# Edge attention with TensorE's spread of head 1 and GpSimd's additions, and routed layers ranked from logits with the first blocks' products in halves

## The chip, the cores and the metric

The kernel runs on one core of one Trainium2 chip. The metric is device time in microseconds (us) of one execution. The kernel before takes 929.78 us, the median of three runs (929.60 to 930.07).

## The reference

A matrix of 625 nodes by 256 features, `x`, goes through four layers. Each layer adds a graph network and then a mixture of experts, both applied to a layer norm of `x`:

```python
x = x + _L0_gnn_ref(_layernorm(x), ...)   # mean over neighbours
x = x + _L0_ffn_ref(_layernorm(x)[None], ...)  # causal attention, then top 2 of 8 experts
x = x + _L1_gnn_ref(_layernorm(x), ...)   # network on each edge, gates
x = x + _L1_ffn_ref(_layernorm(x)[None], ...)  # top 2 of 8 experts
x = x + _L2_gnn_ref(_layernorm(x), ...)   # edge attention, 8 heads
x = x + _L2_ffn_ref(_layernorm(x)[None], ...)  # top 2 of 8 experts, computed densely
x = x + _L3_gnn_ref(_layernorm(x), ...)   # graph U-Net
x = x + _L3_ffn_ref(_layernorm(x)[None], ...)  # top 1 of 8 experts
```

The edge attention of layer 2 over 10,000 edges, with 8 heads of 32 features:

```python
e = s_u[src] + s_v[dst]                  # s_u = x @ W_u.T + b_u, s_v = x @ W_v.T
e = jnp.where(e >= 0, e, 0.2 * e)
m = jax.ops.segment_max(e, dst, num_segments=n_nodes)
e_exp = jnp.exp(e - m[dst])
probs = e_exp / jax.ops.segment_sum(e_exp, dst, num_segments=n_nodes)[dst]
msg = x.reshape(n_nodes, head_dim, num_heads)[src] * probs[:, None, :]
out = jax.ops.segment_sum(msg, dst, num_segments=n_nodes).reshape(n_nodes, dim)
```

A router ranks eight logits of each node; layers 0 and 3 weigh the chosen experts by the softmax over all eight (layer 0 then divides by the sum of its two), layer 1 by a softmax over the two chosen logits.

## The kernel before, in words

The kernel is one program. Each of the five engines has its own list of instructions, written out by hand in the order in which the engine runs them, and the lists meet only through counting semaphores. TensorE writes PSUM banks; VectorE and ScalarE take turns in emptying them. The 625 nodes are five tiles of 125 rows. Where TensorE would wait, it is often given filler: `stay_busy` (line 452, products at line 455) multiplies the identity by itself into a bank that is not read.

**Routed layers (0, 1 and 3).** VectorE's `routing` (lines 1618 to 1749) takes the logits, subtracts the largest (lines 1637 and 1638) and asks ScalarE for the exponential. In layers 0 and 3 it waits for it, sums it, divides, and ranks the resulting probabilities by an 8 by 8 comparison (lines 1649 to 1652); layer 1 ranks the logits themselves. The ranks give `chosen`, from which TensorE's `places` (line 789) counts how many nodes each expert has, behind filler. VectorE then forms the first blocks by a product rather than by a gather (one block in layer 0, two in layer 1), the `slots`, and TensorE's `slot_table` (line 804) turns these into row numbers. With the row numbers GpSimd's `exchange` gathers rows of later blocks from memory (line 2796), four blocks ahead, and scatters results. Behind the row numbers VectorE forms the weights of the experts.

The experts run on blocks of 128 slots. In layer 0 a block is: the rows turned (`turn_rows`, line 825), the up products (`up`, line 840, 44 instructions), silu on ScalarE and the product with the second half on VectorE, the down product (`down`, line 864, 12 instructions at line 871). TensorE runs the up product of block i, the turn of block i+1, the down product of block i-1. Around the start the order is: up 0, filler, down 0, turn 1, up 1, turn 2, up 2, turn 3, down 1. SP loads the wide and narrow weights of block i+2 (lines 2974 to 2988) when the up or down product of block i has freed the buffer. Layer 1 is alike, with 16 up and 8 down instructions a block (lines 987 and 998): up 0, up 1, filler, down 0, down 1, turn 2, up 2, turn 3, up 3, turn 4, down 2; its weights have seven buffers.

**Layer 2, edge attention.** All 8 heads are done densely, as 625 by 625 scores, weighted by a matrix `AT` that counts the edges. A step is one head and one tile of destination nodes, 40 in all. For each head, a row of `uvT` (the source scores) is spread to 125 partitions: head 0 by TensorE, twice (lines 1046 to 1061, once for VectorE, and once behind `emptied()` for ScalarE), the others by ScalarE (`spread`, line 2592, row L2597) from `u_wide`, which SP loads through memory (lines 2923 to 2930). VectorE takes a masked maximum of each step (line 2070) and from five of them the shift of a head (2078, 2080). Then, step by step: ScalarE's `rise` (2599), GpSimd's addition of `raw` (2841), ScalarE's `exponential` (2612; the two share the engine's lines 2610 and 2618), five transposes on TensorE (`turn`, 1065, line 1073), VectorE's product with the counts (`count_edges`, 2083, line 2089), and for each two steps one output of 20 products on TensorE (`output`, 1076, line 1088). Every eight steps ScalarE copies the output sums (2621, line 2627), TensorE turns them back (`turn_output`, line 1098), and VectorE divides them by the softmax's sum and adds them to `X` (`add_sums`, 2092 to 2107). The order on TensorE is

```python
for i in range(steps):
    turn(i)
    if i >= 2 and i % 2 == 0:
        output(i // 2 - 1)
    if i >= 11 and i % 8 == 3:
        turn_output(i // 8 - 1, 0, range(4))
```

Behind the last sums comes the layer norm for the experts: VectorE's five statistics (line 1427), GpSimd's power (`rstd`, line 2748), VectorE's normalised tiles (1433), and TensorE's `transposes` of them with 23 filler products ahead. SP's load of the third expert waits for the last sums (`gat_taken`).

**Layer 3.** `layer3_moe` turns five tiles of hidden activations (lines 1261 to 1282, 40 transposes at line 1273), which ScalarE copies and SP stores for the gathers; behind them `places`, then the slot table. ScalarE computes the router's exponential ahead of these copies.

## Time and profile before

| | |
|---|---|
| median of three runs | 929.78 us |
| the profiled execution's own time | 929.73 us |
| its span in the trace | 927.9 us |
| TensorE products, busy | 860.1 us (93%) |
| VectorE | 436.2 us (47%) |
| ScalarE | 282.4 us (30%) |
| GpSimd | 178.7 us (19%) |
| mean granted TensorE clock | 0.985 |
| moved by DMA | 120.49 MB, 130 GB/s |

The time of a run holds a little more than the span, which goes from the first to the last instruction that the profiler saw. In the rows below PE is TensorE, PEld its loading of weights, DVE VectorE, ACT ScalarE, POOL GpSimd, SP the engine that issues most DMAs. A name such as L871 is a line of the kernel; where one helper writes an instruction, its line stands for all who call it. The granted clock is a share of the full 2.4 GHz. A timeline row gives the start, the length, the engine, the line, the operation, what it writes and reads, how many instructions it groups, and in brackets how long the engine had been idle and what it waited for last.

### The profile page before, as it was taken

To read this page: it belongs to the slowest core of one execution; us is meant where nothing else is said; L and a number is where in the kernel's file an instruction comes from. 1 tells how busy PE (TensorE), PEld (TensorE's weight loads), DVE (VectorE), ACT (ScalarE), POOL (GpSimd) and SP (SyncE) were. 2 spreads that over 40 slices of the span, in tenths; PEclk is the share of its full clock that TensorE was granted. 3 is DMA by queue.
4 is the path that set the end of the run, shared out by engine and by line. 5 is a ranking of instruction groups with operands and counts; after the bars stand their busy time and mean duration, and the time that the engine had idled before them with its cause. 6 is when DMAs were issued, how large, how long until landed. Compare 5 with 4: busy or idle time off the path is not lost.

```text
span 927.9 us, 15512 instructions
## 1 busy us (share of the span) xinstructions
PE 860.1 (93%) x5657; PEld 691.2 (74%) x5657; DVE 436.2 (47%) x1410; ACT 282.4 (30%) x629; POOL 178.7 (19%) x181
## 2 busy tenths in 40 slices
PE   6999998899999999899987779999999999999896
PEld 4786656799999877688966668787787755666765
DVE  7889655522222331642357986522436143440623
ACT  4221552222222114233336983333211112115210
POOL 3001000222221200035425873000100300000230
PEclk9999999999999999999997999999999999999999
DMA  8403002398995603249542000254200100312695
GB/s 296 166 2 96 1 1 56 103 332 318 325 329 213 237 1 137 56 137 314 181 152 96 1 2 1 76 196 147 91 1 1 35 0 1 137 43 94 223 382 214
DMA packets 28151, 120.49 MB, mean 130 GB/s; under 512 B 5539, under 2 KB 10175, under 8 KB 20275
## 3 DMA queue, kind: packets, MB, share of 16 engines
q1 hardware_dynamic: 22514, 104.47, 31.9%
q0 software_dynamic: 5280, 14.95, 4.6%
q8 instruction: 44, 0.72, 0.3%
q14 instruction: 28, 0.22, 0.1%
q10 hardware_dynamic: 285, 0.13, 0.1%
HBM read 106.18 MB, written 13.36 MB: 129 GB/s over the span
## 4 chain that ended last, share of the span: by engine, by line
PE 75%; DVE 14%; issue 4%; ACT 3%; DMA 2%; POOL 1%; DVEq 1%; SPq 0%; POOLq 0%; ACTq 0%
PE PS L856 8%; PE PS L489 6%; PE PS L871 5%; PE PS L923 4%; PE PS L501 4%; PE PS L575 4%; PE PS L907 4%; PE PS L663 3%; PE PS L1316 3%; PE PS L455 3%; PE PS L987 3%; PE PS L998 3%; PE PS L947 2%; PE PS L759 2%; PE PS L472 2%
## 5 line engine op out<-in xcount | busy, mean ns | idle before, releaser
L455 PE MATMUL PS<-const 128*128 128x128 f32 x678 | 88.1, 283 | 5.5 <-DVE X L1412 2.2
L455 PEld LDWEIGHTS PS<-const 128*128 128x128 f32 x678 | 82.1, 196 | 11.4 <-issue 4.1
L856 PE MATMUL PS<-HT,ring 128*128 128x128 f32 x680 | 79.1, 275 | 3.3 <-DVE HT L1575 1.7
L856 PEld LDWEIGHTS PS<-HT,ring 128*128 128x128 f32 x680 | 78.4, 192 | 4.6 <-issue 3.9
L2803 POOL DMA_INDIRECT slot_rows<-ST,route x41 | 41.4, 1010 | 148.9 <-ACT ST L2522 96.0
L2748 POOL TENSOR_TENSOR col<-col,power 125x4 f32<-125x4 f32 (+2 forms) x13 | 11.9, 919 | 292.2 <-DVE col L1405 212.5
L2841 POOL TENSOR_TENSOR arena<-arena,ring 125x625 f32<-125x625 f32 x40 | 55.7, 1419 | 28.0 <-ACT arena L2610 24.2
L1987 DVE TENSOR_TENSOR HT<-HT,PS 128x256 f32<-128x256 f32 (+1 forms) x51 | 19.1, 376 | 88.7 <-ACT HT L2511 70.5
L871 PE MATMUL PS<-ring,HT 128*128 128x256 f32 x204 | 46.8, 380 | 0.0
L1799 DVE TENSOR_SCALAR HT<-MB 125x628 bf16<-125x628 f16 x106 | 40.0, 377 | 10.0 <-PE PS L663 5.8
L663 PE MATMUL PS<-HT 125*128 125x126 bf16 x530 | 39.0, 230 | 3.5 <-DVE HT L1800 3.4
L2796 POOL DMA_INDIRECT arena<-flat_rows,route x31 | 32.0, 1032 | 48.8 <-DVE route L1730 40.0
L1088 PE MATMUL PS<-w,HT 125*64 125x125 f32 x400 | 28.6, 294 | 13.4 <-DVE w L2089 13.4
L871 PEld LDWEIGHTS PS<-ring,HT 128*128 128x128 f32 x204 | 37.5, 190 | 4.6 <-issue 0.2
L2511 ACT ACTIVATE HT<-PS 128x256 f32<-128x256 f32 (+1 forms) x51 | 17.8, 349 | 71.1 <-PE PS L856 55.0
L663 PEld LDWEIGHTS PS<-HT 125*128 125x128 bf16 x530 | 32.6, 103 | 9.2 <-DVE HT L1800 8.0
L1761 DVE SCALAR_TENSOR_TENSOR X<-PS,comb,X 125x256 f32<-125x256 f32 x40 | 17.0, 478 | 43.1 <-PE PS L575 42.6
L1088 PEld LDWEIGHTS PS<-w,HT 125*64 125x64 f32 x400 | 23.6, 148 | 17.2 <-DVE w L2089 17.1
L2089 DVE TENSOR_TENSOR w<-PS,AT 125x625 f32<-125x625 f32 x40 | 31.8, 805 | 9.2 <-PE PS L1073 9.2
L907 PE MATMUL PS<-XT,ring 128*128 128x250 f32 (+1 forms) x128 | 35.1, 426 | 0.9 <-ACTq L2548 0.9
L575 PE MATMUL PS<-ring,HT 128*125 128x256 f32 x160 | 35.8, 379 | 0.0
L1073 PE MATMUL PS<-const,arena 125*125 125x125 f32 x200 | 31.8, 305 | 3.3 <-DVE w L2089 3.0
(482 smaller groups left out, 1668.4 us busy)
## 6 DMA issues: line engine op xcount, KB each, us to landing
ring<-in_experts SPq DMA_DIRECT2D x17, 1386.0 KB, 6.6
ring<-in_experts SPq DMA_DIRECT2D x17, 768.0 KB, 6.5
ring<-in_experts SPq DMA_DIRECT2D x11, 1026.0 KB, 7.5
arena<-in_experts SPq DMA_DIRECT2D x10, 1024.0 KB, 10.6
ring<-in_experts SPq DMA_DIRECT2D x7, 1024.0 KB, 8.8
arena<-in_experts SPq DMA_DIRECT2D x6, 1026.0 KB, 8.4
arena<-in_gnn SPq DMA_DIRECT2D x5, 1024.0 KB, 5.7
ring<-in_experts SPq DMA_DIRECT2D x8, 513.0 KB, 3.7
```

What stands on the lines that cost most here:

```text
L455: pe.matmul(PS[:, bank, at:at + 128], ident, ident, start=True, stop=True)
L489: mm = pe.matmul(PS[0:c, bank, 0:D], src_t[:, k, c0:c0 + c], wr_[:, k, :], start=(k == 0), stop=(k == KD - 1))
L501: mm = pe.matmul(PS[0:c, bank, 0:D + 1], adj[0:sc, s, c0:c0 + c], XWE[0:sc, s, :], start=(s == 0), stop=(s == len(ts) - 1))
L575: mm = pe.matmul(PS[0:TP, 5 + t // 2, (t % 2) * D:(t % 2 + 1) * D], hid[:, k, t * TP:(t + 1) * TP], w2[:, k, :], start=(k == 0), stop=(k = ...
L663: mm = pe.matmul(PS[:, base + m // 2, 0:4 * PAIR].rearrange("p (r n) -> p r n", r=2)[:, :, at:at + WIN], src_hot[w % 2][:, q, m * TP:m * T ...
L856: mm = pe.matmul(PS[:, bank, at:at + SLOTS], both[:, j, k, m * 128:(m + 1) * 128], xs[0][i % 2][:, k, :], start=(k == 0), stop=(k == KD - 1))
L871: mm = pe.matmul(PS[:, 5 + i % 2, 0:D], gated[i % 2][:, k, :], w2_[:, k, :], start=(k == 0), stop=(k == M0 - 1))
L907: mm = pe.matmul(PS[:, ch % 4, 0:c], w1_[:, k, m * 128:(m + 1) * 128], xt_of[L][:, k, c0:c0 + c], start=(k == 0), stop=(k == KD - 1))
L1088: mm = pe.matmul(PS[64 * half:64 * half + 64, b % 2, at:at + TP], XH[:, s, h * 64:(h + 1) * 64], weighted[:, i % 4, s, :], start=(s == 0), ...
L1799: dve.tensor_scalar(src_hot[w % 2][:, q, :], iota16, srcf[:, j], None, ALU.is_equal)
L2803: pool.indirect_dma_start(slot_rows[L], bass.IndirectOffsetOnAxis(to_row[:, i:i + 1], 0), ys[L][:, b, :], None, bounds_check=2 * N + BLOCK ...
L2841: pool.tensor_tensor(bent[:, i % 3, :], rising[:, i % 3, :], raw[h % 2][:, t, :], ALU.add).then_inc(bent_ready, 1)
```

## The change

In the routing the ranks come from the logits in all three layers. The largest logit and the subtraction move behind `chosen`, the wait for the exponential, and with it the sum, the reciprocal and the product, move behind the row numbers. `places` has 9 and 8 filler products instead of 13 and 9. In layer 0 block 1's rows are turned ahead of block 0's down product, which is cut in two; its second half runs behind block 1's up product and block 2's turn. In layer 1 the same is done with block 1's down product and block 2's turn and up product.

In the edge attention the spreads stream all 128 rows of `uvT`'s memory, zero outside the 40 that are filled, and the second spread of head 0 needs no wait. TensorE spreads head 1 ahead of `turn(1)`, in place of ScalarE. Filler stands before the first turns and turn 31. An output is issued behind the turn that follows the one it had been issued behind. VectorE writes the divided sums of the first four batches to a buffer (ROOT), and GpSimd adds them to `X`, behind its own steps 18, 26, 34 and 39. The layer norm behind it is split three tiles and two, with the first three tiles' statistics ahead of the last sums, and its transposes have 17 filler products instead of 23. In layer 3 `places` goes ahead of the last tile's transposes, and ScalarE's router work behind its copies.

```diff
@@ routing
             def places(L):
...
-                stay_busy(bank, {0: 13, 1: 9, 3: 0}[L])
+                stay_busy(bank, {0: 9, 1: 8, 3: 0}[L])
...
-                link(dve.tensor_reduce(s5[0], lg, AX.X, ALU.max))
-                dve.tensor_tensor(ev, lg, wide(s5[0]), ALU.subtract).then_inc(logit_ready, 1)
-                if L != 1:
-                    dve.wait_ge(exp_ready, L + 1)
-                    link(dve.tensor_reduce(s5[1], ev, AX.X, ALU.add))
-                    link(dve.reciprocal(s5[2], s5[1]))
-                    link(dve.tensor_tensor(pr, ev, wide(s5[2]), ALU.mult))
-                by, weight = (lg, ev) if L == 1 else (pr, pr)
+                weight = ev if L == 1 else pr
...
-                other = by.unsqueeze(2).broadcast_to([TP, NT, NX, NX])
-                own = by.unsqueeze(3).broadcast_to([TP, NT, NX, NX])
+                other = lg.unsqueeze(2).broadcast_to([TP, NT, NX, NX])
+                own = lg.unsqueeze(3).broadcast_to([TP, NT, NX, NX])
...
                 dve.tensor_scalar(chosen[:, 0:NT, :], rank, K - 0.5, None, ALU.is_lt).then_inc(chosen_ready, 1)
+                link(dve.tensor_reduce(s5[0], lg, AX.X, ALU.max))
+                dve.tensor_tensor(ev, lg, wide(s5[0]), ALU.subtract).then_inc(logit_ready, 1)
...
                                          ALU.add).then_inc(rows_ready, 1)
-                if L == 1:
-                    dve.wait_ge(exp_ready, L + 1)
+                dve.wait_ge(exp_ready, L + 1)
+                if L != 1:
+                    link(dve.tensor_reduce(s5[1], ev, AX.X, ALU.add))
+                    link(dve.reciprocal(s5[2], s5[1]))
+                    link(dve.tensor_tensor(pr, ev, wide(s5[2]), ALU.mult))
@@ TensorE, layer 0
-                stay_busy(7, 6)
-                down(0)
+                stay_busy(7, 4)
                 turn_rows(0, 1)
+                down(0, 0, M0 // 2)
                 for i in range(1, BLOCKS[0] + 1):
                     if i < BLOCKS[0]:
                         up(i)
                     if i + 1 < BLOCKS[0]:
                         turn_rows(0, i + 1)
-                    if i > 1:
-                        down(i - 1)
+                    down(i - 1, M0 // 2 if i == 1 else 0)
@@ TensorE, edge attention
-                    mm = pe.matmul(PF[0:TP, 1024 + c0:1024 + c1], ident[0:NX, 0:1].broadcast_to([NX, TP]), uvT[0:NX, c0:c1],
+                    mm = pe.matmul(PF[0:TP, 1024 + c0:1024 + c1], ident[:, 0:1].broadcast_to([128, TP]), uv_all[:, c0:c1],
                                    start=True, stop=True)
...
+                def spread(h, at):
+
+                    for c0, c1 in ((0, 512), (512, N)):
+                        mm = pe.matmul(PF[0:TP, at + c0:at + c1], ident[:, h:h + 1].broadcast_to([128, TP]), uv_all[:, c0:c1],
+                                       start=True, stop=True)
+                    mm.then_inc(u_full, 1)
+
+                spread(0, 0)
                 emptied()
-                pe.wait_ge(act_free, n["a"])
-                for c0, c1 in ((0, 512), (512, N)):
-                    mm = pe.matmul(PF[0:TP, c0:c1], ident[0:NX, 0:1].broadcast_to([NX, TP]), uvT[0:NX, c0:c1],
-                                   start=True, stop=True)
-                mm.then_inc(u_full, 1)
...
-                stay_busy(4, 10)
+                stay_busy(4, 12)
+                idle_products = {1: 2, 2: 4, 3: 5, 31: 2}
...
+                    stay_busy(pt, idle_products.get(i, 0))
                     pe.wait_ge(gat_exp, i + 1)
...
                 for i in range(steps):
+                    if i == 1:
+                        pe.wait_ge(shift_ready, 2)
+                        spread(1, 1024)
                     turn(i)
-                    if i >= 2 and i % 2 == 0:
+                    if 3 <= i < steps - 1 and i % 2 == 1:
+                        output((i - 3) // 2)
+                    if i == steps - 2:
                         output(i // 2 - 1)
...
-                transposes(XN, busy=23)
+                transposes(XN, busy=17)
@@ TensorE and ScalarE, layer 3
                 for t in range(NT):
+                    if t == NT - 1:
+                        places(3)
                     turn_hidden(t)
-                places(3)
...
-                gating(3)
                 for t in range(NT):
                     take_hidden(t)
+                gating(3)
@@ VectorE, edge attention
-                        add_sums(i // 8 - 1, 0, 8).then_inc(gat_y, 1)
+                        b = i // 8 - 1
+                        if b >= 2:
+                            dve.wait_ge(gat_taken, b - 1)
+                        normalise(b, 0, 8, normalised[b % 2])[1].then_inc(gat_y, 1)
                 count_edges(steps - 1)
+                dve.wait_ge(gat_taken, 4)
                 dve.wait_ge(gat_turned, 5)
-                add_sums(4, 0, 6)
+                link(add_sums(4, 0, 6))
+                for t in range(3):
+                    ins = dve.bn_stats(stats[:, t, :], X[:, t, :])
+                link(ins)
+                variance(0, 3)
                 dve.wait_ge(gat_turned, 6)
                 ins = add_sums(4, 6, 8)
                 ins.then_inc(gat_taken, 1)
-                dve.wait_ge(gat_taken, 1)
+                dve.wait_ge(gat_taken, 5)
+                for t in range(3, NT):
+                    ins = dve.bn_stats(stats[:, t, :], X[:, t, :])
+                link(ins)
...
-                layer_norm(X, XN, True)
+                layer_norm(X, XN, True, measured=True, split=3)
@@ ScalarE, edge attention
                 for i in range(NX * NT):
-                    if i == 2:
-                        spread(1)
@@ GpSimd, edge attention
+            pool.memset(uv_all, 0.0)
             pool.memset(wuv, 0.0).then_inc(wuv_ready, 1)
...
                 pool.tensor_tensor(bent[:, i % 3, :], rising[:, i % 3, :], raw[h % 2][:, t, :], ALU.add).then_inc(bent_ready, 1)
+                if i in (18, 26, 34, NX * NT - 1):
+                    b = i // 8 - 2 if i < NX * NT - 1 else 3
+                    pool.wait_ge(gat_y, b + 1)
+                    for x, j, n_t in runs_of_tiles(b, 0, 8):
+                        ins = pool.tensor_tensor(x, x, normalised[b % 2][:, j:j + n_t], ALU.add)
+                    ins.then_inc(gat_taken, 1)
...
-            rstd()
+            rstd_parts(3)
```

## Rows read from the trace of the kernel before

**Rows 1.** Windows of edge attention: stretch, busy PE, PEld, DVE, ACT, POOL, PEclk, DMA, GB/s

```profile
488.00:490.00 2.00, 1.56 (x2) 0.82 (x3) 1.86 (x10) 0.00 (x0) 0.00 (x0) 0.56 0.19 68
...
556.00:558.00 2.00, 2.00 (x14) 1.83 (x10) 0.77 (x1) 0.72 (x2) 1.59 (x2) 0.63 0.00 0
```

**Rows 2.** Timeline of layer 0's routing, VectorE and GpSimd

```profile
156.82 0.20 DVE L1637 TENSOR_REDUCE col<-gate 125x5 f32<-125x40 f32 x1
...
158.24 0.49 DVE L1649 TENSOR_TENSOR scratch<-gate 125x320 f32<-125x320 f32 x1
...
170.98 1.30 POOL L2796 DMA_INDIRECT arena<-flat_rows,route  x1 [19.35 <-DVE route L1730]
```

**Rows 3.** Timeline of layer 0's first blocks, TensorE

```profile
172.40 1.50 PE L455 MATMUL PS<-const 128*128 128x128 f32 x12
173.93 2.83 PE L871 MATMUL PS<-ring,HT 128*128 128x256 f32 x12
...
177.72 4.70 PE L856 MATMUL PS<-HT,ring 128*128 128x128 f32 x40 [0.75 <-issue]
...
184.82 4.70 PE L856 MATMUL PS<-HT,ring 128*128 128x128 f32 x40 [1.74 <-DVE HT L1575]
```

**Rows 4.** DMA issues around 171 us, us to landing; and all gathers of line 2796

```profile
arena<-flat_rows,route POOLq DMA_INDIRECT x1, 3.1
...
DMA to landing us min/median/max: 2.8/5.4/11.3
```

**Rows 5.** Timeline of layer 1's routing and first blocks, VectorE and TensorE

```profile
387.10 0.20 DVE L1637 TENSOR_REDUCE col<-gate 125x5 f32<-125x40 f32 x1
...
387.45 0.49 DVE L1649 TENSOR_TENSOR scratch<-gate 125x320 f32<-125x320 f32 x1
...
403.83 3.62 PE L998 MATMUL PS<-ring,HT 128*128 128x256 f32 x16
...
408.54 2.02 PE L987 MATMUL PS<-HT,ring 128*128 128x128 f32 x16 [0.87 <-issue]
```

**Rows 6.** Timeline of the edge attention's start, three engines

```profile
488.44 2.43 PE L1059 MATMUL PS<-HT,const 8*125 8x512 f32 x4 [0.63 <-issue]
...
490.91 2.13 ACT L2610 ACTIVATE arena<-PS,gate 125x625 f32<-125x625 f32 x3 [4.52 <-PE PS L1059]
...
496.96 0.81 DVE L2070 CUSTOM_DVE_ANT_0 ring<-PS,MB 125x625 f32<-125x625 f32 x1 [4.59 <-ACT PS L2597]
```

**Rows 7.** Timeline of the edge attention's middle, VectorE

```profile
523.46 0.69 DVE L2105 TENSOR_TENSOR X<-X,PS 125x160 f32<-125x160 f32 x2
...
542.72 0.81 DVE L2089 TENSOR_TENSOR w<-PS,AT 125x625 f32<-125x625 f32 x1 [1.40 <-PE PS L1073]
```

**Rows 8.** Costliest groups, GpSimd's additions: busy, mean ns of one, idle before, its end

```profile
L2841 POOL TENSOR_TENSOR arena<-arena,ring 125x625 f32<-125x625 f32 x40 | 55.7, 1419 | 28.0 <-ACT arena L2610 24.2
```

**Rows 9.** Timeline of the edge attention's end, TensorE

```profile
554.90 1.29 PE L1088 MATMUL PS<-w,HT 125*64 125x125 f32 x20 [2.19 <-DVE w L2089]
...
558.17 2.13 PE L1088 MATMUL PS<-w,HT 125*64 125x125 f32 x20
560.23 1.35 PE L1073 MATMUL PS<-const,arena 125*125 125x125 f32 x10
...
571.05 1.29 PE L1088 MATMUL PS<-w,HT 125*64 125x125 f32 x20 [0.46 <-DVE w L2089]
```

**Rows 10.** Timeline behind the last sums, VectorE

```profile
573.13 0.16 DVE L2096 TENSOR_SCALAR gate<-PS 125x2 f32<-125x2 f32 x1 [0.84 <-PE PS L1098]
...
574.10 1.73 DVE L1427 BATCH_NORM_STATS2 col<-X 125x6 f32<-125x256 f32 x5
...
577.88 1.70 DVE L1433 TENSOR_SCALAR XN<-X,col 125x256 f32<-125x256 f32 x5 [1.36 <-POOL col L2748]
```

**Rows 11.** Timeline of layer 3's routing, TensorE

```profile
856.64 4.80 PE L1273 MATMUL PS<-const,HT 128*125 128x128 f32 x40
...
861.27 0.19 PE L795 MATMUL PS<-MB,route 125*125 125x48 bf16 x1
```

More of the change, by code:

```diff
@@ L291, in build @@
         XH = view(HT, 0, TP, NT, NX * 64)
-        uvT = HT[0:40, 3900:3900 + N]
+        uv_all = HT[:, 3900:3900 + N]
+        uvT = uv_all[0:40]
         wuv = view(HT, 4540, 128, KD, 40)
@@ L303, in build, with runs_of_tiles @@
         wn = col[:, 244:247]
+        normalised = [ROOT[:, b, :].rearrange("p (j c) -> p j c", c=32) for b in range(2)]
+        def runs_of_tiles(b, j0, j1):
+            x, j, runs = X[:, :, :].rearrange("p t (c h) -> p h t c", h=NX), j0, []
+            while j < j1:
+                h, t = divmod(8 * b + j, NT)
+                n_t = min(NT - t, j1 - j)
+                runs.append((x[:, h, t:t + n_t], j, n_t))
+                j += n_t
+            return runs
         no_edge = col[:, 240:241]
@@ L862, in up, with down @@
                         mm.then_inc(pair_full, 1)
-                def down(i):
+                def down(i, k0=0, k1=M0):
                     w2_ = ring[:, i % 2, WIDE0:SLOT0].rearrange("p (k n) -> p k n", k=M0)
@@ L869, in down @@
                         pe.wait_ge(ys_taken, BASE[0] + i - 1)
-                    for k in range(M0):
+                    for k in range(k0, k1):
                         mm = pe.matmul(PS[:, 5 + i % 2, 0:D], gated[i % 2][:, k, :], w2_[:, k, :],
                                        start=(k == 0), stop=(k == M0 - 1))
-                    mm.then_inc(ys_full, 1)
+                    if k1 == M0:
+                        mm.then_inc(ys_full, 1)
                 stay_busy(3, 5)
@@ L990, in up, with down @@
                             mm.then_inc(act1_full, 1)
-                def down(i):
+                def down(i, k0=0, k1=M1):
                     w2_ = expert1[i % 7][:, KD * HID1:KD * HID1 + M1 * D].rearrange("p (k n) -> p k n", k=M1)
@@ L996, in down @@
                         pe.wait_ge(ys_taken, BASE[1] + i - 1)
-                    for k in range(M1):
+                    for k in range(k0, k1):
                         mm = pe.matmul(PS[:, 5 + i % 2, 0:D], acted1[i % 2][:, k, :], w2_[:, k, :],
                                        start=(k == 0), stop=(k == M1 - 1))
-                    mm.then_inc(ys_full, 1)
+                    if k1 == M1:
+                        mm.then_inc(ys_full, 1)
                 stay_busy(3, 5)
@@ L1010, in layer1_moe @@
                 down(0)
-                down(1)
                 turn_rows(1, PICKED[1])
+                down(1, 0, M1 // 2)
                 for i in range(PICKED[1], BLOCKS[1] + 1):
@@ L1017, in layer1_moe @@
                         turn_rows(1, i + 1)
-                    if i > PICKED[1]:
-                        down(i - 1)
+                    down(i - 1, M1 // 2 if i == PICKED[1] else 0)
                 pe.wait_ge(ys_taken, BASE[1] + BLOCKS[1])
@@ L1419, in add_and_measure, with layer_norm @@
                 link(ins)
-            def layer_norm(src, dst, signal, measured=False, times=1.0, plus=1e-5):
+            def layer_norm(src, dst, signal, measured=False, times=1.0, plus=1e-5, split=NT - 1):
                 mv = col[:, 64:64 + NT * 2].rearrange("p (t s) -> p t s", t=NT)
                 if measured:
-                    variance(NT - 1, NT, times, plus)
+                    variance(split, NT, times, plus)
                 else:
@@ L1430, in layer_norm @@
                 for t in range(NT):
-                    if t == 0 or measured and t == NT - 1:
+                    if t == 0 or measured and t == split:
                         dve.wait_ge(rstd_ready, n["norm"] - (measured and t == 0))
@@ L2097, in add_sums @@
                     link(dve.reciprocal(rden, den))
-                    link(dve.tensor_tensor(y[:, j0:j1, 0:32], y[:, j0:j1, 0:32],
-                                           rden.unsqueeze(2).broadcast_to([TP, j1 - j0, 32]), ALU.mult))
-                    xs = X[:, :, :].rearrange("p t (c h) -> p h t c", h=NX)
-                    j = j0
-                    while j < j1:
-                        h, t = divmod(8 * b + j, NT)
-                        n_t = min(NT - t, j1 - j)
-                        ins = dve.tensor_tensor(xs[:, h, t:t + n_t], xs[:, h, t:t + n_t], y[:, j:j + n_t, 0:32], ALU.add)
-                        j += n_t
+                    if dst is None:
+                        dst = y[:, j0:j1, 0:32]
+                    return dst, dve.tensor_tensor(dst, y[:, j0:j1, 0:32], rden.unsqueeze(2).broadcast_to([TP, j1 - j0, 32]),
+                                                  ALU.mult)
+                def add_sums(b, j0, j1):
+                    y, ins = normalise(b, j0, j1)
+                    link(ins)
+                    for x, j, n_t in runs_of_tiles(b, j0, j1):
+                        ins = dve.tensor_tensor(x, x, y[:, j - j0:j - j0 + n_t], ALU.add)
                     return ins
@@ L2748, in rstd, with rstd_parts @@
                 pool.tensor_tensor(col[:, 8 + t0:8 + t1], col[:, t0:t1], power[:, t0:t1], ALU.pow).then_inc(rstd_ready, 1)
-            def rstd_parts():
-                rstd(0, NT - 1)
-                rstd(NT - 1, NT)
+            def rstd_parts(split=NT - 1):
+                rstd(0, split)
+                rstd(split, NT)
             def bias_to_x(bias, normed):
```

9 lines of the change are left out of this document (5 added, 4 removed).

## The prediction

> **What bounds the kernel now.** I read the page first: TensorE is busy almost throughout and leads the chain of waits, so a stage gains only where that engine idles, runs at half clock or has to issue its products in a poor order. I then read the windows of the edge attention (layer 2, about 486 to 578 us) for the granted clock. In two of them it is near half of full speed, that is at 1.2 instead of 2.4 GHz [rows 1]. The timelines of the changed stages follow, stage by stage. What to see in each: in layers 0 and 1 a chain of short VectorE steps before the first expert block, and then holes on TensorE around the first blocks [rows 2, 3, 5]; in the edge attention a late start, a middle in which VectorE is full, and an end in which TensorE's order sets the pace [rows 6 to 10].
>
> The sum is made against the profiled execution, 929.73 us, which is 0.05 below the median of 929.78.
>
> **Layer 0.** Ranking from logits takes max, subtraction, ScalarE's exponential, sum, reciprocal and product off the path to the ranks: the step at 158.24 can start at 156.82, so 1.42 is gained [rows 2]. Max and subtraction now run while TensorE forms the places. Sum, reciprocal and product (about 0.23 each, 0.7) return in front of the weights, behind the row numbers; VectorE then starts on the first block 0.7 earlier instead of 1.42, and still ahead of ScalarE's last silu piece of that block, so nothing waits for them. The filler falls from 13 to 9 products with the path, and costs nothing.
>
> Then the order: before, the down product of block 0 (12 instructions, 2.83) ran whole, then block 1's rows were turned, and TensorE idled 0.75 before block 1's up product and 1.74 before block 2's [rows 3]. Now the turn comes first and one half (1.4) stands in each hole. That closes 0.75 and 1.4 of 1.74: 2.15. What can take it back is the gather of block 1, which now has no down product in front of it. It was issued at 170.98 [rows 2] and landed 3.1 later [rows 4]; 1.42 earlier that is 172.7. TensorE reaches the turn at about 172.0 (filler start 172.40 less 1.42, plus 8 of the 12 instructions of 1.50 [rows 3]) and waits 0.7. The down product used to start at 173.93, less 1.42 is 172.5, so only about 0.3 is lost. Bounds: at the median landing of 5.4 [rows 4] it is 2.3 more. I take 3.1 because that is this very gather. SP's next weight loads hang on the up and down products: the narrow load of block 2 waits for the second half, now behind block 1's up product, yet that still ends sooner than before and the weights are wanted two blocks later. **Layer 0: 1.42 + 2.15 - 0.3 = 3.2**, from 0.9 to 3.6.
>
> **Layer 1** ranked from logits already; only max and subtraction leave the path, 387.45 - 387.10 = 0.35 [rows 5]. Two down products took 3.62, and the hole of 0.87 before the third up product stands a second time before the fourth; a half is 0.9 and fills each. That is 0.35 + 1.74 less 0.2 for the gather, which lands after 3.1 here too, and 0.4 because later gathers share a busy DMA. SP's load of the ninth block waits for the second down product, which now ends some 2.6 later, but its weights are wanted six blocks on. **1.5**, from -0.5 (median landing) to 2.0.
>
> **Edge attention, start.** The spread of head 0 took 2.43 after a hole of 0.63 [rows 6], most of it at half clock [rows 1]. Now it follows the transposes directly and streams 128 rows of which 40 are filled. If the clock holds, it costs half, 1.2, and ends at 487.8 + 1.2 = 489.0; ScalarE's first rise then starts 1.8 before 490.91. Behind it: rise 0.7 (three took 2.13 [rows 6]), GpSimd's addition 1.42 [rows 8], exponential like a rise 0.7, turn 0.7 (half of ten instructions' 1.35 [rows 9]) and TensorE's spread of head 1 at 1.2, in place of ScalarE's, which stood behind two exponentials: 4.7, with hand-overs 5.0, so 494.0. VectorE's masked maximum of head 1 waited for it until 496.96, idle for 4.59 [rows 6]. **3.0**; 0 if the clock stays low, as the twelve filler products and the turn then stand in front of the new spread.
>
> **Middle.** Four groups of additions to X leave VectorE, 0.69 or a little more each [rows 7]: 2.8. One long wait for TensorE of 1.40 follows such a pause [rows 7], and goes if TensorE no longer idles into half clock: 4.2 at most. On ScalarE five rises and exponentials of 0.7 take 7.0 a head, and a spread of 0.7 and part of a sums copy bring it to about 8, so it has nearly VectorE's load; I take 2.5. Issuing each output product one turn later lets the next count start without it, but ScalarE's copy of the sums comes 0.7 later. GpSimd gets ten additions of 1,024 elements in all; at its 1.42 for 625 [rows 8] that is 2.3, with starts perhaps 5, against 28.0 of idle [rows 8]. Bounds 0 and 4.5.
>
> **End.** From 554.90 to the end of the last output product at 571.05 + 1.29 = 572.34 are 17.4 us [rows 9]. TensorE's work in it at full clock is 6 outputs of 1.29 (7.7), 9 turns of 0.68 (6.1), 7 small transposes (0.9) and now two filler products (0.5): 15.2, if the filler and the shorter pause on VectorE keep the clock that fell there [rows 1, 9]. That is 2.2. Behind it the split norm takes three of five statistics (1.04 of 1.73), three aggregates (0.3) and GpSimd's power (a wait of 1.36) off the path, while the last sums start about 0.8 later because the statistics outgrow the hole of 0.84 [rows 10]: 1.9, less 0.3 for filler that still runs when the first tiles are ready. **3.8**, from 1.5 to 5. SP's expert loads wait for the last sums, as before.
>
> **Layer 3: 0.** The ranks come 1.42 sooner, but the places now stand behind four of five tiles' transposes, which start at 856.64 and take 4.80; TensorE gets there at 860.5 instead of 861.27 [rows 11]. The 0.7 gained is given back by the three steps in front of the weights, for which the bias product waits. ScalarE's copies and SP's ten stores start a little sooner. Bounds -0.5 and 0.5.
>
> Sum: 3.2 + 1.5 + 3.0 + 2.5 + 3.8 + 0 = 14.0, so 929.73 - 14.0 = 915.7; I say 916.0.
>
> **The rivals.** (a) The start keeps half clock: 3.0 is gone, 919. For it: the fall came within a stretch in which TensorE was busy [rows 1]. Against it: the products there used few rows, and these are full now. 0.14. (b) ScalarE and GpSimd become the bound of the middle: 2.5 is gone and GpSimd's additions hold back some exponentials, 919. For it: ScalarE's sum above. 0.13. (c) The first gathers land late, since they are now the next thing TensorE wants: 2.3 in layer 0 and about 2 in layer 1, 920. For it the median of 5.4, against it the 3.1 [rows 4]. 0.10. (d) More than I count: the shorter pauses keep all three engines fed and the middle gives its 4.5 and the end its 5, near 912. 0.10. (e) The other sign: the granted clock stays halved through the whole edge attention. An output then takes 2.13 as at 558.17, a turn about 1.1 in the same ratio [rows 9]: 20 outputs and 40 turns are 87, and with two spreads and the small transposes the last output ends about 10.7 late. Less 6.3 kept elsewhere this gives about 934. It decides once some three quarters of the stage run halved. Against it: now only short parts do, and filler was added. 0.03. The transposes speak on it as well: forty without a product between ran in 4.80, 0.12 each [rows 11], the pace of the filler (1.50 for twelve [rows 3]), so they hold the fast clock.
>
> The Trainium skill says otherwise (TensorE: Matmul & The Clock Gate, Part 4, PE-mode transpose): a transpose does not count as a busy TensorE in the way a product does, so the full clock does not engage for it. By that rule case (e) would be the likely one and the time near 934; the forty transposes at full pace disagree.
>
> **How the numbers follow.** My forecast gets 0.50. The range runs from 910.5, below (d), to 922.0, which holds (a) to (c) with some loss in a second term. Anything from 927.9 to 931.6 would be the same, since 0.2%, 1.9 us, is about what a measurement of this kernel can tell from no change. Faster takes all cases but (e) and the chance that several losses meet: 0.95; same 0.02; slower 0.03.
>
> **What would show it.** Right: the first turn of rows ahead of the down halves and no hole over 0.5 before the second and third up product in layer 0; the masked maximum of head 1 starting some 5 us behind the end of head 0's spread instead of 6; granted clock at 1.00 throughout; normalised tiles about 3.8 sooner after the same count. Wrong: a wait on the gather above 1.5, a window of the edge attention near 0.5, ScalarE or GpSimd without idle time in the middle, or filler still running when the norm's tiles are ready.

## The result and the profile after

The changed kernel takes 922.16 us (median of six runs, 919.76 to 923.38), 0.9926 of the time before (95% interval 0.9908 to 0.9943); in a second set of runs 920.60 us, 0.9925 (0.9900 to 0.9950). That is 7 us faster where 14 were forecast, and 0.16 us outside the range.

The profiled execution took 919.76 us, 10.0 less than the one of before, and is the fastest of its six; the one of before was among its slower ones. So the stages are read from this trace, and what each is worth from several executions.

Layers 0 and 1, the timeline of TensorE in the changed kernel (start, length, engine, line, what it does, idle before):

```profile
172.80 0.44 PE L843 MATMUL PS<-const,arena 128*128 128x128 f32 x2 [0.70 <-DMA arena<-flat_rows,route]
173.08 1.46 PE L883 MATMUL PS<-ring,HT 128*128 128x256 f32 x6
174.38 4.63 PE L868 MATMUL PS<-HT,ring 128*128 128x128 f32 x40
...
181.41 4.70 PE L868 MATMUL PS<-HT,ring 128*128 128x128 f32 x40 [0.45 <-DVE HT L1598]
...
315.03 1.79 PE L484 MATMUL PS<-const,XN 125*128 125x125 f32 x10 [1.65 <-DVE XN L1456]
...
421.72 0.44 PE L843 MATMUL PS<-const,arena 128*128 128x128 f32 x2 [0.82 <-DMA arena<-flat_rows,route]
...
438.14 0.44 PE L843 MATMUL PS<-const,arena 128*128 128x128 f32 x2 [1.26 <-DMA arena<-flat_rows,route]
```

The third up product of layer 0 starts at 181.41 instead of 184.82 [rows 3]: 3.41 gained, the wait on the first gather 0.70, the holes closed but for 0.45. Then two things that the prediction did not have. Behind layer 0's last block TensorE waits 1.65 us at 315.03 for the norm, and its clock is granted at half from 316.67 to 320.09. Layer 1 waits 2.1 us for gathers in the middle of the layer.

The norm waits for the experts' results, which SP reads back from memory. The readback's issue and VectorE's first use of it, before:

```profile
306.73 2.01 SPq L2969 DMA_DIRECT2D arena<-slot_rows  x4
...
310.13 1.01 DVE L1604 SCALAR_TENSOR_TENSOR X<-arena,route,X 125x256 f32<-125x256 f32 x2 [10.98 <-DMA arena<-slot_rows]
```

and after:

```profile
303.33 3.27 SPq L3007 DMA_DIRECT2D arena<-slot_rows  x4
...
308.05 1.00 DVE L1627 SCALAR_TENSOR_TENSOR X<-arena,route,X 125x256 f32<-125x256 f32 x2 [12.33 <-DMA arena<-slot_rows]
```

It is issued 3.40 us sooner and takes 4.72 us instead of 3.40.

The start of the edge attention, four engines:

```profile
480.38 2.27 PE L1052 MATMUL PS<-XT,HT 128*40 128x375 f32 x8 [0.49 <-DVE XT L1509]
...
484.51 1.33 PE L1071 MATMUL PS<-HT,const 128*125 128x512 f32 x4
484.72 0.66 SPq L2965 DMA_DIRECT2D arena<-u_rows  x2
485.88 2.12 ACT L2643 ACTIVATE arena<-PS,gate 125x625 f32<-125x625 f32 x3 [2.72 <-PE PS L1071]
489.87 1.23 PE L1071 MATMUL PS<-HT,const 128*125 128x512 f32 x4
491.14 0.81 DVE L2090 CUSTOM_DVE_ANT_0 ring<-PS,MB 125x625 f32<-125x625 f32 x1 [2.00 <-PE PS L1071]
```

The spread of head 0 takes 1.33 instead of 2.43, and the masked maximum of head 1 starts 5.3 us behind its end instead of 6.1 [rows 6], as forecast. The stage is counted here from the first product of the source scores, at 480.38 now and at 483.62 before. So counted, the masked maximum comes 10.8 us into the stage instead of 13.3: 2.6 of the 3.0 that were forecast. Then, 20 us after SP issued its two loads of spread scores, on ScalarE and TensorE, and in the windows of that stretch (columns as in [rows 1]):

```profile
504.72 0.70 ACT L2630 ACTIVATE PS<-arena 125x625 f32<-125x625 f32 x1 [3.02 <-DMA arena<-u_rows]
506.30 1.39 PE L1090 MATMUL PS<-const,arena 125*125 125x125 f32 x5 [3.53 <-ACT arena L2651]
```

```profile
500.00:502.00 2.00, 1.85 (x26) 1.50 (x25) 2.00 (x6) 1.71 (x3) 2.00 (x3) 1.00 0.32 138
...
504.00:506.00 2.00, 0.00 (x0) 0.00 (x0) 0.55 (x1) 1.28 (x2) 0.00 (x0) 0.60 0.00 0
506.00:508.00 2.00, 1.70 (x9) 1.51 (x11) 2.00 (x6) 2.00 (x4) 1.01 (x1) 0.50 0.00 0
508.00:510.00 2.00, 2.00 (x21) 1.68 (x17) 1.89 (x5) 2.00 (x4) 2.00 (x3) 0.50 0.03 8
```

ScalarE's spread of head 3 waits 3.02 us for the second load, TensorE stands still for 3.53, and its clock is then granted at half until 511.2. The load's size and time show in the DMA issues:

```profile
arena<-u_rows SPq DMA_DIRECT2D x1, 1525.9 KB
arena<-u_rows SPq DMA_DIRECT2D x1, 610.4 KB
```

Counted by ScalarE's exponentials, the stage stood 5.8 us ahead of before at its sixth step (3.2 of them from the layers ahead of it) and 2.4 at its twelfth: 1.2 lost to the wait, 2.2 to the halved clock. The page's chain shows the same:

```profile
PE 74%; DVE 11%; DMA 6%; issue 4%; ACT 3%; POOL 1%; DVEq 0%; SPq 0%; POOLq 0%; ACTq 0%
```

DMA holds 6% of it, where before it held 2%. The end of the stage is as forecast in its norm (TensorE's last output, and VectorE's normalised tiles):

```profile
564.03 1.29 PE L1105 MATMUL PS<-w,HT 125*64 125x125 f32 x20 [0.46 <-DVE w L2109]
...
568.95 1.86 DVE L1456 TENSOR_SCALAR XN<-X,col 125x256 f32<-125x256 f32 x5
```

From the last output's start to the tiles are 4.92 us instead of 6.83 [rows 9, 10]: 1.91, the forecast's 1.9.

### The profile page after: what moved, and what is told of

Its sections match the earlier page's. It is cut to its first block, busy times and chain, and to the rows that moved or that the text cites. A ratio compares the mean times of both kernels' runs of the same rounds, so it can differ in the third digit from the quotient of the medians.

```text
span 918.0 us, 15530 instructions
## 1 busy us (share of the span) xinstructions
PE 855.9 (93%) x5665; PEld 685.1 (75%) x5665; DVE 434.0 (47%) x1401; ACT 281.6 (31%) x628; POOL 183.7 (20%) x193
## 4 chain that ended last, share of the span: by engine, by line
PE 74%; DVE 11%; DMA 6%; issue 4%; ACT 3%; POOL 1%; DVEq 0%; SPq 0%; POOLq 0%; ACTq 0%
PE PS L868 8%; PE PS L501 6%; PE PS L935 5%; PE PS L883 5%; PE PS L513 4%; PE PS L675 4%; PE PS L587 4%; PE PS L919 4%; PE PS L1339 3%; PE PS L467 3%; DMA arena<-flat_rows,route 2%; PE PS L959 2%; DMA arena<-u_rows 2%; PE PS L1010 2%; PE PS L999 2%
## 5 line engine op out<-in xcount | busy, mean ns | idle before, releaser
L2779 POOL TENSOR_TENSOR col<-col,power 125x4 f32<-125x4 f32 (+4 forms) x14 | 12.5, 896 | 289.1 <-DVE col L1428 210.4
L1090 PEld LDWEIGHTS PS<-const,arena 125*125 125x125 f32 x200 | 25.7, 195 | 15.9 <-issue 7.9
L2090 DVE CUSTOM_DVE_ANT_0 ring<-PS,MB 125x625 f32<-125x625 f32 x40 | 31.2, 803 | 7.6 <-ACT PS L2630 3.5
```

Source lines behind the costliest of these rows:

```text
L1090: mm = pe.transpose(PF[0:TP, at:at + TP], ex[:, i % 3, s * TP:(s + 1) * TP], ident[0:TP, 0:TP])
```

## The experiments

Two theories stood against each other at first. One: the forecast gains are there, and two transfers whose times did not move with them, SP's load of spread scores and the ways through memory in layers 0 and 1, give half back. The other: the middle of the edge attention is bound by ScalarE or VectorE, and its terms were too large.

**e1, the routed part alone.** The change's edits in routing, `places` and the two layers' blocks, on the kernel before:

```diff
-                other = by.unsqueeze(2).broadcast_to([TP, NT, NX, NX])
+                other = lg.unsqueeze(2).broadcast_to([TP, NT, NX, NX])
...
                 turn_rows(0, 1)
+                down(0, 0, M0 // 2)
```

> The kernel before with only the routed part of the change: ranks from logits in layers 0, 1 and 3, fewer filler products, first down products in halves in layers 0 and 1. The edge attention is as before, and layer 3 keeps its old order. By the prediction's sum 4.7 us faster than before (3.2 in layer 0, 1.5 in layer 1). By the theory that the gain of layer 0 is given back behind its last block, where the results' way through memory ends later and the clock falls to half: under 2.5 faster, with a hole of over 1 us ahead of the transposes of the next norm.

930.22 us, ratio 1.0022 (1.0002 to 1.0042): no gain at all. One part of that is an accident of the cut. In layer 3 ScalarE now waited for the router ahead of the copies that TensorE's transposes need (timelines of ScalarE and TensorE):

```profile
852.41 0.24 ACT L2364 ACTIVATE gate<-gate 125x40 f32<-125x40 f32 x1 [3.94 <-DVE gate L1648]
...
853.18 3.14 PE L1273 MATMUL PS<-const,HT 128*125 128x128 f32 x24 [1.85 <-ACT w L2703]
```

So the change's order of layer 3, costed at zero, is what keeps the late exponential from costing about 3 us.

**e5, the same with layer 3's order.**

```diff
+                    if t == NT - 1:
+                        places(3)
                     turn_hidden(t)
-                places(3)
...
-                gating(3)
                 for t in range(NT):
                     take_hidden(t)
+                gating(3)
```

> The first experiment's kernel with the change's order of layer 3 added: its number counts ahead of the last tile's transposes and ScalarE's router work behind its copies. The first experiment lost 2.9 us between the hidden layer and the slot table of layer 3. If that came from ScalarE waiting for the router, which is now asked for later, ahead of the copies that TensorE needs, the loss is gone here and the whole is 4 to 5 us faster than before, as the prediction's sum has it. If it came from the halved products or the ranks, it stays, and the whole is within 1 us of before.

927.53 us, ratio 0.9980 (0.9959 to 1.0001). The transposes run without the hole, yet only 1 to 2 us of the 4.7 are there. In its profile layer 1 waits 3.74 us for gathers, and the clock is halved from 418.5 to 421.9 behind the longest wait of 2.26.

**e2, the edge attention's part alone.**

```diff
+                spread(0, 0)
...
+                    if 3 <= i < steps - 1 and i % 2 == 1:
+                        output((i - 3) // 2)
...
-                layer_norm(X, XN, True)
+                layer_norm(X, XN, True, measured=True, split=3)
```

> The kernel before with only the edge attention's part of the change (spreads, idle products, output order, GpSimd's additions, split norm, transposes' filler). By the prediction's sum 9.3 us faster. By the theory that ScalarE's spread of head 3 now waits for SP's second load of spread scores: 5 to 6 us faster, with that wait near 3 us and half clock behind it, as the load is issued at the same distance from the stage's start as before.

925.01 us, ratio 0.9966 (0.9943 to 0.9988): 3 us, less than either theory had.

**e3, three heads in the first load.** On the changed kernel:

```diff
-                for b, (h0, h1) in enumerate(((1, 3), (3, NX))):
+                for b, (h0, h1) in enumerate(((1, 4), (4, NX))):
...
-                    if h == 3:
+                    if h == 4:
                         act.wait_ge(u_in[1], 16)
```

> The changed kernel with one edit: SP's two loads of spread scores hold heads 1 to 3 and 4 to 7 instead of 1 to 2 and 3 to 7, so ScalarE's spread of head 3 needs only the first load. If the wait of 3.0 us for the second load and the half clock behind it cost what the steps show (1.2 and 2.2 us), 3 to 4 us faster than the changed kernel and no granted clock under 1.00 between 500 and 515 us. If ScalarE or VectorE bound the middle anyway, under 1 us, and the lost time shows as another wait before the sixteenth step. If the first load with three heads now lands late, the first rise of head 1 waits.

917.23 us, ratio 0.9892 (0.9866 to 0.9918): 3.4 us below the changed kernel on the same chip (e4 below); the two intervals still touch, and e15 against e9 tells them apart further down. ScalarE's spread of head 3 and the windows around it:

```profile
502.61 0.70 ACT L2630 ACTIVATE PS<-arena 125x625 f32<-125x625 f32 x1 [1.35 <-DVE col L2100]
```

```profile
502.00:504.00 2.00, 0.32 (x3) 0.13 (x2) 1.90 (x6) 1.39 (x3) 0.84 (x1) 1.00 0.13 54
504.00:506.00 2.00, 1.81 (x25) 1.68 (x25) 2.00 (x6) 2.00 (x4) 1.11 (x1) 1.00 0.00 0
506.00:508.00 2.00, 1.82 (x16) 1.40 (x14) 2.00 (x6) 2.00 (x4) 2.00 (x3) 1.00 0.00 0
```

It waits for VectorE's shift now and not for the DMA, and the clock stays at 1.00 through the whole stage. The load is a cause, then, and the wait that is left there, 1.35 us, is for VectorE.

The half clock does not go with the load's wait alone. With three heads first TensorE still pauses for 1.87 us in this place. Behind that pause e3 and e16 keep the full clock, while e9 and e12 lose it for 3.41 us (e9 from 500.17 to 503.58; a window of it):

```profile
500.00:502.00 2.00, 1.79 (x10) 1.60 (x11) 2.00 (x6) 2.00 (x4) 1.09 (x1) 0.54 0.00 0
```

Their stages are 1.1 us longer for it. With two heads first all four profiles lose the clock there, three of them for 6.83 us.

**e4, the change again**, unedited.

> The changed kernel once more, unedited, on the same chip as the other runs: 7 us faster than before, within 1.5. If the hole of 1.65 us ahead of the first norm of layer 1 and the half clock behind it are fixed by the program, both show again; if they hang on how fast the memory answers in one execution, the hole differs by over 0.5 us.

920.60 us as above. The hole ahead of layer 1's norm is 0.98 here and the clock behind it full; the stall at the second load (half clock from 503.9 to 510.7) is the same. The stall belongs to the program, the length of the hole to the execution.

**e6, the kernel before again**, unedited.

> The kernel before, unedited, profiled a second time. If the four half-clock stretches inside the edge attention of the first profile are fixed by the program, they stand at the same steps here. If they hang on the single execution, they stand elsewhere or are fewer, and the stage's length differs from the first profile's by over 1.5 us: then a part of the 9.3 us that the prediction counted for this stage is a loss that not every execution of before has.

Its edge attention has two half-clock stretches, not four; the spread of head 0 runs at full clock here and the steps behind it do not (windows):

```profile
488.00:490.00 2.00, 2.00 (x17) 1.79 (x16) 2.00 (x7) 1.50 (x3) 0.58 (x1) 1.00 0.25 102
496.00:498.00 2.00, 0.84 (x4) 0.84 (x5) 2.00 (x6) 1.67 (x3) 1.08 (x1) 0.67 0.35 150
498.00:500.00 2.00, 1.24 (x9) 0.95 (x10) 2.00 (x5) 0.00 (x0) 0.00 (x0) 0.50 0.31 131
```

From the first product of the source scores to the first transpose of the norm the stage took 92.46 us instead of 94.73. In all six profiles of an unchanged edge attention (before, e6, e1, e5 and two below): 94.73, 92.46, 91.25, 94.79, 91.27, 92.50, mean 92.83. The execution on which the sum was made is 1.9 us longer than that mean.

**e7, additions back on VectorE; e8, spreads of 8 rows**, both on e3. In e7 GpSimd's additions and the waits for them go as well; e8 changes the first of TensorE's three spreads in the same way as the helper shown, which writes the other two:

```diff
-                        normalise(b, 0, 8, normalised[b % 2])[1].then_inc(gat_y, 1)
+                        add_sums(i // 8 - 1, 0, 8).then_inc(gat_y, 1)
```

```diff
-                        mm = pe.matmul(PF[0:TP, at + c0:at + c1], ident[:, h:h + 1].broadcast_to([128, TP]), uv_all[:, c0:c1],
+                        mm = pe.matmul(PF[0:TP, at + c0:at + c1], ident[0:NX, h:h + 1].broadcast_to([NX, TP]), uvT[0:NX, c0:c1],
```

> The changed kernel with three heads in SP's first load, and with the additions of the first four batches to X back on VectorE. By the prediction's term for the middle (2.8 us leave VectorE, 2.5 taken) 2 to 3 us slower than the third experiment. By the rival that ScalarE bounds the middle, whose rises and exponentials come to 7.0 us a head, under 1 us slower, with ScalarE as good as without idle time between the second and the seventh head in both.

> The changed kernel with three heads in SP's first load, and with TensorE's three spreads streaming the 8 rows that they need instead of 128. If the full rows keep the clock, as the prediction took it, the granted clock falls to half around the second spread as it did before, and the masked maximum of head 1 starts 2 to 3 us later against the stage's start. If only the order (no waits between the transposes and the spread) mattered, the clock stays and the time is within 1 us of the third experiment.

e7: 921.79 us, 0.9924 (0.9901 to 0.9947). e8: 918.44 us, 0.9888 (0.9869 to 0.9908), as e3. Neither is settled by its time, since layer 1 moves each by several us. In e8's profile it waited 5.7 us for gathers, the largest sum of all:

```profile
421.70 0.44 PE L843 MATMUL PS<-const,arena 128*128 128x128 f32 x2 [1.53 <-DMA arena<-flat_rows,route]
...
434.86 0.44 PE L843 MATMUL PS<-const,arena 128*128 128x128 f32 x2 [1.74 <-DMA arena<-flat_rows,route]
...
448.35 0.44 PE L843 MATMUL PS<-const,arena 128*128 128x128 f32 x2 [2.06 <-DMA arena<-flat_rows,route]
```

**e9 to e11, the gathers of layer 1 one block sooner**, on e3, on the kernel before, and on e5. A gather needs only that its buffer has been turned, but stood in GpSimd's queue behind a scatter that waits for a later down product:

```diff
+                early = int(L == 1)
-                for i in range(AHEAD[L]):
+                for i in range(AHEAD[L] + early):
                     gather(L, i)
...
-                    if i + AHEAD[L] < BLOCKS[L]:
-                        gather(L, i + AHEAD[L])
+                    if i + AHEAD[L] + early < BLOCKS[L]:
+                        gather(L, i + AHEAD[L] + early)
```

> The third experiment's kernel (three heads in the first load) with one more edit: in layer 1 GpSimd issues each gather ahead of the scatter behind which it stood, one block (3.7 us) sooner. If TensorE's waits for late gathers in layer 1 (2.1 to 5.7 us in the profiles of the change, 1.4 and 1.6 in those of before) are what takes the gain of layers 0 and 1 back, they are gone or under 0.5 us and the time falls 2 to 4 us below the third experiment's 917. If the memory's bandwidth is the limit, the gathers land as much later as they are issued sooner, and the time stays.

> The kernel before with the same edit alone. It had 1.4 and 1.6 us of such waits in two profiles, so 1 to 2 us faster; if the waits are as long as in the changed kernel in most executions, 3 to 4 us.

> The fifth experiment's kernel (the routed layers' part of the change with layer 3's order, edge attention as before) with the gathers of layer 1 one block sooner. The fifth was 1 us faster than before where the prediction's sum has 4.7. If the difference went into the waits for gathers in layer 1 (3.7 us in its profile, with a half-clock stretch behind one of them), this is 3 to 5 us faster than the fifth. If it went into the clock elsewhere, under 1.5 us.

e9: 914.18 us, 0.9850 (0.9828 to 0.9872). e10: 926.07, 0.9974 (0.9959 to 0.9989). e11: 921.48, 0.9934 (0.9912 to 0.9956). In e9's timeline of GpSimd the fourth gather goes out ahead of the first scatter (line 2834):

```profile
402.35 1.00 POOL L2827 DMA_INDIRECT arena<-flat_rows,route  x1 [0.30 <-issue]
403.80 1.02 POOL L2834 DMA_INDIRECT slot_rows<-ST,route  x1 [0.45 <-issue]
```

No gather but the first (0.16) is waited for, so bandwidth is not the limit. The runs of e9 lie within 2.2 us, those of e3 within 5.6. e11 is 4.3 us below e5: the routed part has its gain back. The same edit gives 2.4 on the kernel before, and the changed kernel gains as much from it (e15 below against the change, 0.9900 to 0.9926). So the waits were a loss before, too; that the change lengthens them shows in the profiles alone: 1.41, 1.65, 1.75, 1.15 us without the routed part (mean 1.5), and 2.08, 2.08, 2.13, 3.18, 3.22, 3.74, 5.68 with it (mean 3.2).

**e12, e2 with three heads in the first load.**

```diff
-                for b, (h0, h1) in enumerate(((1, 3), (3, NX))):
+                for b, (h0, h1) in enumerate(((1, 4), (4, NX))):
```

> The second experiment's kernel (only the edge attention's part of the change) with three heads in SP's first load. By the prediction's sum for this stage 9.3 us faster than before; the second was 3 us faster. If the late load with its half clock is all that is missing, 6 to 7 us faster than before by the 3.4 that the third experiment gained, and 2 to 3 us of the 9.3 were in the one profiled execution of before, whose edge attention ran slower than in most.

924.29 us, 0.9954 (0.9934 to 0.9974), with runs from 919.0 to 928.9: 4.3 us where 6 to 7 were expected, and too wide to say more than that the gain is over 2 us.

**e13 to e16, all with the early gathers**: e9 with e7's edit, e9 with e8's edit, e9 with SP's loads as in the change, and e12 with e9's edit.

> The ninth experiment's kernel (three heads first, gathers of layer 1 one block sooner) with the additions of four batches back on VectorE. By the prediction's term for the middle 2.5 us slower than the ninth's 914.2, with bounds 0 and 4.5; the profile of the seventh experiment, read against the third's, says 4 to 5.

> The ninth experiment's kernel with TensorE's spreads streaming 8 rows instead of 128. If the number of rows does nothing, within 1 us of the ninth. If the full rows keep the clock in the edge attention's start, 1.5 to 3 us slower.

> The changed kernel with the gathers of layer 1 one block sooner and SP's loads as in the change (heads 1 to 2, then 3 to 7). Against the ninth this takes away only the shift of head 3. If that wait and its half clock cost 3.4 us, this is 3 to 4 us slower than the ninth; as the stage now starts sooner by no more than the load's issue does, an unchanged stage's start gives the same cost.

> The edge attention's part of the change with three heads first, and the gathers of layer 1 one block sooner, on the kernel before. Against the tenth experiment (926.1, only the gathers) it shows what the edge attention's part is worth without the late gathers' noise. By the twelfth 4 us, by the profiles (7.8 in the stage, less about 1.8 that the stage is shorter in other profiles of before) 6 us, by the prediction 9.3.

| run | us | ratio to before (interval) |
|---|---|---|
| e9 | 914.18 | 0.9850 (0.9828 to 0.9872) |
| e13, additions on VectorE | 917.23 | 0.9887 (0.9869 to 0.9905) |
| e14, spreads of 8 rows | 915.88 | 0.9874 (0.9857 to 0.9892) |
| e15, two heads first | 918.56 | 0.9900 (0.9883 to 0.9916) |
| e16, edge attention's part only | 918.00 | 0.9898 (0.9881 to 0.9915) |

With the gathers out of the way the parts add up. Ratios divided by one another and times 928: the routed part is worth 4.5 us (e9 against e16) or 3.7 (e11 against e10); the edge attention with three heads 7.1 (e16 against e10) or 7.9 (e9 against e11); the late load costs 4.7 (e15), the additions on VectorE 3.5 (e13), the short spreads 2.3 (e14); each is good to about 2.5, so the times alone do not tell the short spreads' cost from nothing. The stage's length in the profiles agrees:

| edge attention | lengths, us | mean |
|---|---|---|
| as before | the six above | 92.83 |
| changed (two heads first) | 89.32, 90.13, 89.96, 88.58 | 89.50 |
| three heads first | 85.80, 86.91, 86.94, 85.80 | 86.36 |
| and additions on VectorE | 91.05, 91.43 | 91.24 |
| and spreads of 8 rows | 87.92, 87.96 | 87.94 |

In e14 TensorE was busy with the short spread and the filler behind it when the clock fell, where e9 kept it (window of e14, 6 us into the stage):

```profile
482.00:484.00 2.00, 2.00 (x11) 2.00 (x11) 1.97 (x7) 1.65 (x3) 1.47 (x1) 0.50 0.31 128
```

Both profiles with 8 rows lose 1.0 us by VectorE's first product with the counts (2 to 3 were expected in e8), and have half clock in that place; none of the ten with 128 rows has.

## Why the prediction was wrong, step by step

| step | forecast | what the runs showed |
|---|---|---|
| Layer 0, blocks | 3.2 | 3.4, then 0.8 given back behind the last block |
| Layer 1 | 1.5 | about 1.8, less about 1.7 of longer waits for gathers |
| Edge attention, start | 3.0 | 2.6 against the profiled execution, 2.0 against six |
| middle, and order at the end | 2.5 + 2.2 | as changed 1.2 against the profiled execution, -0.3 on average against six; with three heads first 4.7 (e3), and 2.8 on average against six |
| split norm | 1.9 - 0.3 | 1.6 |
| Layer 3 | 0 | 0.4 |

**The step that failed** is the middle of the edge attention. It costed ScalarE's spreads as work, and asked of SP's queue only for the expert loads at the stage's end. SP's own load for those spreads, 1.5 MB issued at 484.72 and landed at 504.6, was in no term and in no bound. Before, its issue and ScalarE's spread of head 3 were:

```profile
487.96 0.66 SPq L2927 DMA_DIRECT2D arena<-u_rows  x2
...
509.33 0.69 ACT L2597 ACTIVATE PS<-arena 125x625 f32<-125x625 f32 x1 [1.80 <-DVE col L2080]
```

The trace has the load's semaphore complete at 507.13, after 19.2 us: 2.2 us ahead of its use (1.4 in e6), which hid it. The change moved the chain forward by 2.6 us beyond the load's issue, and the load took 0.7 longer. That used the cover up, and the clock fell in TensorE's pause. Cost 3.1 (profiles) to 4.7 us (e15). None of the rivals was this one; of the prediction's own signs of being wrong, it is the window near 0.5 that came.

Even with the load out of the way the 4.7 of the middle and the order are not all there. From the masked maximum of head 1 to the last output the six profiles of before take 72.8 us on average, the four with three heads first 69.9. The two with the additions back on VectorE (e7 and e13) take 74.6 and 75.0, more than before, though they keep the new order of the outputs and the filler. So these show no gain of their own; no run took them out alone.

**The reference execution.** The sum took the half-clock stretches of one execution as the program's own, above all in the 3.0 of the start and the 2.2 of the end. Six profiles put the same stage at 92.83 on average, so 1.9 us of the 9.3 were not there to be gained in most executions. The 10.0 us between the two profiled executions hold one more such stretch, of before, in layer 1's routing (392.7 to 396.1), which no term counted and e6 does not have.

**Layer 0** was sized well: rank 1.35 sooner, the gather's wait 0.70, the holes closed. What it left out is the way of the results through memory behind the last block, whose end moved by less: in twelve profiles with the routed part the hole ahead of layer 1's norm is 0.52 to 1.65 (mean 1.06), in six without it 0 to 0.56 (mean 0.22). Why the readback takes longer (4.72 instead of 3.40 us above) is open: SP's weight loads are issued behind it in both, and no run here moved them.

**Layer 1**'s step had the right mechanism for the halves (the stage behind it starts 4.16 us sooner in e9 than in e16, which is 3.4 of layer 0 less 1.1 more hole, plus 1.8), and "0.4 because later gathers share a busy DMA" was too small: the mean wait grew by 1.7.

With the stage's means the parts come to 3.3 (92.83 less 89.50) + 2.6 + 0.1 + 0.4 = 6.4, against 7 measured.

**The rivals.** (a) did not come: the start kept its clock, and by the profiles of e8 and e14 the full rows were the reason, worth 1.6 us of the stage (by time 2.3 in e14 and nothing in e8). (b) did not: with additions on VectorE the stage is 4.9 us longer, nearly twice the 2.5 taken, which speaks for VectorE as its bound. A part of that is the clock, as both these profiles have a second half-clock stretch (at 536.1 in e7, at 544.9 in e13); by time the additions are worth 3.5. (c) held the right kind of cause in the wrong place: the first gathers came as costed, the later ones of layer 1 did not. (d) did not: middle and order together gave 1.2 of their 4.7 as changed. (e) did not: the third experiment's stage, 200 transposes among 400 output products and filler, ran without half clock. That again speaks against the rule named in the prediction (the Trainium skill, TensorE: Matmul & The Clock Gate, Part 4, PE-mode transpose), though less plainly than the forty transposes of [rows 11], which had no product between.

## What to carry to other kernels

When a stage is to start sooner, list every transfer that it consumes with its issue, its landing and its slack to the first use, the ones that nobody waits for now among them: a gain is worth at most the smallest slack until that transfer moves too. Where two queue entries have different needs, put the one that needs less first (the gathers here, 2.4 us on the kernel before). Make a sum of stages against several executions, or at least ask which of its microseconds come from a granted clock that another execution may have elsewhere. The version with the larger first load and the early gathers, e9, is the fastest: 914.18 us, 0.9850 of before, against 0.9926 for the change.

## What had not been expected of the hardware

- The half-clock stretches of one program move between executions. Before had them at 488.3, 498.5, 539.5 and 556.5 in the edge attention in one profile, at 496.7 and 537.6 in the other, which has one more at 732.2, where the first has none. In the middle of the stage each fall stands within 2 us of one of TensorE's longer pauses, and the same pauses passed at full clock in other executions; near the spreads the clock also fell while TensorE was busy (e14).
- Two loads of 2.1 MB, spread from a few rows to 125 partitions, took 19 to 20 us at 100 to 150 GB/s with the DMA engines some 0.3 busy, alone on the queue. 0.31 of 16 engines is as much as five of them would give; no run here changed the loads' shape.
- Late gathers may make a part of the scatter between runs: 919.0 to 928.9 us for e12 (twelve runs), 916.8 to 919.9 for e16 (five), which differs by the gathers alone. On the kernel before the same edit left the scatter as it was (e10, 923.5 to 928.5; before, 925.8 to 931.2), so this is not settled.
